# Loads ahead of the stores, rows in pieces, and the first matrices on ACT's queue

## The edit

Rows of a layer are loaded by 4 DMAs of 9 partitions in pieces of 512 columns instead of 9 DMAs of 4 partitions with whole rows of 4096. SP waits for the parameters ahead of the rows instead of behind them. The rows and taps of the second layers are issued ahead of all stores. The first matrices of the first mixing are loaded by ACT, behind its 14 copies of sets, and ACT makes the waits for the taps and for 8 stores that SP made.

```diff
+        def load_mix_on(queue, m, n):
+            src = mix_dram[m].rearrange("b (g i o) -> i b g o", g=GROUPS, i=CG)
+            for r in range(PH):
+                queue.dma_start(mixw[m][CG * r:CG * (r + 1)], src[:, bass.ds(PB * n, PB)]).then_inc(mix_loaded[m], 16)
...
             def load_rows(m):
-                for k in range(EXPERTS + 1):
-                    sp.dma_start(rows[m][k::CG, :], expert_rows[m][k]).then_inc(rows_loaded[m], 16)
+                for r in range(PH):
+                    into = rows[m][CG * r:CG * r + EXPERTS + 1, :].rearrange("k (n c) -> k n c", n=SETS)
+                    sp.dma_start(into, expert_rows[m][r].rearrange("n k c -> k n c")).then_inc(rows_loaded[m], 16)
...
-            load_rows(0)
             sp.wait_ge(par_loaded, 16)
+            load_rows(0)
             load_taps(0)
             load_x(0)
+            load_rows(1)
+            load_taps(1)
...
             for j in range(AHEAD):
                 store_agg(j)
-                if j == 1:
-                    load_rows(1)
-                if j == 9:
-                    load_taps(1)
                 if j == 11:
                     sp.wait_ge(diff_ready[0], PRODUCTS)
                     load_x(1)
-            sp.wait_ge(taps_ready, 1)
-            for j in range(SETS):
-                sp.wait_ge(agg_stored[j], 16)
-            load_mix(0, 0)
...
             for j in range(AHEAD):
                 take_agg(j)
+
+            act.wait_ge(taps_ready, 1)
+            for j in range(SETS):
+                act.wait_ge(agg_stored[j], 16)
+            load_mix_on(act, 0, 0)
...
     def expert_rows(w, eye):
         w = np.asarray(w)[..., 0].transpose(0, 2, 1)
-        return np.concatenate([w, eye[None]], axis=0).reshape(w.shape[0] + 1, 4, -1)
+        w = np.concatenate([w, eye[None]], axis=0).reshape(w.shape[0] + 1, 4, 8, -1)
+        return w.transpose(1, 2, 0, 3)
```

More of the change, by code:

```diff
@@ L189, in load_rows @@
             def load_rows(m):
-                for k in range(EXPERTS + 1):
-                    sp.dma_start(rows[m][k::CG, :], expert_rows[m][k]).then_inc(rows_loaded[m], 16)
+                for r in range(PH):
+                    into = rows[m][CG * r:CG * r + EXPERTS + 1, :].rearrange("k (n c) -> k n c", n=SETS)
+                    sp.dma_start(into, expert_rows[m][r].rearrange("n k c -> k n c")).then_inc(rows_loaded[m], 16)
             def columns_of(m, j):
                 return mix_dram[m].rearrange("b (r c) -> b r c", r=PH)[:, :, j * BANK:(j + 1) * BANK]
[L196 to L200, removed]
+            sp.wait_ge(par_loaded, 16)
             load_rows(0)
-            sp.wait_ge(par_loaded, 16)
             load_taps(0)
             load_x(0)
+            load_rows(1)
+            load_taps(1)
             def store_agg(j):
@@ L232, in step @@
                     sp.wait_ge(taps_ready, 2)
-                    load_mix(1, 0)
+                    load_mix_on(sp, 1, 0)
                 if has_back(i):
@@ L239, in step @@
                         sp.wait_ge(mix_done[1], PB * (i - 1))
-                        load_mix(1, i - 1)
+                        load_mix_on(sp, 1, i - 1)
                 if not (whole(i) and i + 2 >= PAIRS):
@@ L245, in step @@
                     sp.wait_ge(mix_done[0], PB * (i + 1))
-                    load_mix(0, i + 1)
+                    load_mix_on(sp, 0, i + 1)
             pipeline(sp, step)
@@ L333, in _ @@
             pe.wait_ge(att_t_ready, 1)
-            pe.wait_ge(rows_loaded[0], 16 * (EXPERTS + 1))
+            pe.wait_ge(rows_loaded[0], 16 * PH)
             aggregate(0, 0, half_of(0))
@@ L345, in _ @@
                 if j == SETS:
-                    pe.wait_ge(rows_loaded[1], 16 * (EXPERTS + 1))
+                    pe.wait_ge(rows_loaded[1], 16 * PH)
                 pe.wait_ge(agg_taken, j - 1)
```

## What the kernel has to compute

```python
x = x + conv1d(x, L0_weight, groups=4, taps=9, pad=4) + (cond @ L0_c_weight.T + fside)[:, :, None]
x = x + mixed(x, cond, L1)
x = x + conv1d(x, L2_weight, groups=4, taps=9, pad=4) + (cond @ L2_c_weight.T + fside)[:, :, None]
x = x + mixed(x, cond, L3)

def mixed(x, c, p):                       # 8 experts
    h = gelu(gelu(c @ p.W0 + p.b0) @ p.W1 + p.b1)
    att = softmax(h @ p.W2 + p.b2)        # (128, 8)
    agg_w = einsum('bk,koi->boi', att, p.weight)
    return einsum('boi,bih->boh', agg_w, x) + (att @ p.bias_k)[:, :, None]
```

## The kernel as it stood

| what | value |
| --- | --- |
| time, median of 3 runs | 2517.83 us (2517.56 to 2518.23) |
| the profiled execution: time / span | 2519.63 us / 2517.8 us |
| granted TensorE clock, mean | 0.985 |
| TensorE busy | 2474.5 us, 98% |
| VectorE (DVE) busy | 2127.3 us, 84% |
| ScalarE (ACT) busy | 1526.2 us, 61% |
| DMA | 357.24 MB, mean 142 GB/s |
| chain that ended last, by engine | PE 96%, DMA 2%, SPq 1% |

### Profiler output for the unedited kernel

The page is one execution under the profiler, slowest core; times in us unless marked ns, Lnnn a source line. Parts: engine busy times, 40 slices in busy tenths (PEclk is TensorE's granted clock), DMA queues, the critical chain, the costliest instruction groups (busy, mean ns, idle before and its releaser), DMA issues.

```text
span 2517.8 us, 99073 instructions
## 1 busy us (share of the span) xinstructions
PE 2474.5 (98%) x45240; PEld 1474.5 (59%) x45240; DVE 2127.3 (84%) x795; ACT 1526.2 (61%) x1117; POOL 19.0 (1%) x27
## 2 busy tenths in 40 slices
PE   7799999999999999999999999999999999999998
PEld 2344444445555555556666666666666666666665
DVE  4698898898898898898898898898898898898883
ACT  4466666666666666666666666666666666666664
POOL 1100000000000000000000000000000000000000
PEclk6899999999999999999999999999999999999999
DMA  8544444434434434434434434434434434434433
GB/s 262 201 127 153 138 125 153 138 125 152 139 125 152 140 125 150 141 125 150 142 125 149 143 125 148 144 125 147 144 125 146 146 125 146 146 125 144 147 94 119
DMA packets 186067, 357.24 MB, mean 142 GB/s; under 512 B 12770, under 2 KB 143850, under 8 KB 153194
## 3 DMA queue, kind: packets, MB, share of 16 engines
q1 hardware_dynamic: 185584, 355.12, 45.2%
q10 hardware_dynamic: 450, 1.61, 0.3%
HBM read 205.69 MB, written 150.99 MB: 142 GB/s over the span
## 4 chain that ended last, share of the span: by engine, by line
PE 96%; DMA 2%; SPq 1%; ACT 0%; DVE 0%; issue 0%; DVEq 0%
PE psum L353 61%; PE psum L419 35%; DMA diff<-expert_rows 1%; DMA xin<-x 1%; SPq L191 0%; DMA outb<-expert_rows 0%; PE psum L327 0%; ACT shared L532 0%; SPq L187 0%; DVE y L677 0%; SPq L209 0%; DVE diff L627 0%; PE psum L311 0%; DVE y L675 0%; ACT outb L583 0%
## 5 line engine op out<-in xcount | busy, mean ns | idle before, releaser
L353 PE MATMUL psum<-diff,prod_w 32*64 32x512 f32 x28672 | 1691.5, 588 | 2.9 <-ACT y L532 2.1
L353 PEld LDWEIGHTS psum<-diff,prod_w 32*64 32x64 f32 x28672 | 959.7, 131 | 633.8 <-issue 304.9
L627 DVE TENSOR_TENSOR diff<-xin 128x2052 f32<-128x2052 f32 x256 | 992.8, 3933 | 320.0 <-PE psum L353 288.3
L419 PE MATMUL psum<-y,mixw 32*64 32x512 f32 x16384 | 1030.4, 590 | 16.2 <-DVE y L677 16.2
L419 PEld LDWEIGHTS psum<-y,mixw 32*64 32x64 f32 x16384 | 578.7, 132 | 358.8 <-issue 186.9
L627 DVE TENSOR_TENSOR diff<-x 128x2055 f32<-128x2055 f32 x256 | 572.3, 2314 | 9.9 <-ACT x L596 9.9
L596 ACT ACTIVATE x<-psum,bias_now 128x2048 f32<-128x2048 f32 x128 | 252.6, 1974 | 204.5 <-PE psum L419 204.5
L583 ACT ACTIVATE outb<-psum,bias_now 128x2048 f32<-128x2048 f32 x128 | 251.9, 1968 | 200.4 <-PE psum L419 191.3
L548 ACT COPY shared<-psum 128x2048 f32<-128x2048 f32 x128 | 238.8, 1866 | 175.0 <-PE psum L353 175.0
L675 DVE TENSOR_TENSOR y<-y,shared 128x2048 f32<-128x2048 f32 x128 | 295.2, 2306 | 22.6 <-ACT y L559 22.6
L677 DVE TENSOR_TENSOR y<-y,shared 128x2048 f32<-128x2048 f32 x128 | 295.2, 2307 | 1.5 <-ACT y L561 1.5
(11 more groups left out here) (52 smaller groups left out, 64.4 us busy)
## 6 DMA issues: line engine op xcount, KB each, us to landing
xin<-x SPq DMA_DIRECT2D x128, 1024.0 KB, 6.9
out<-outb SPq DMA_DIRECT2D x128, 1024.0 KB, 4.8
mixw<-mix_dram SPq DMA_DIRECT2D x512, 128.0 KB, 5.6
mix_dram<-shared SPq DMA_DIRECT2D x8, 1024.0 KB, 11.6
mix_dram<-y SPq DMA_DIRECT2D x8, 1024.0 KB, 14.1
y<-experts ACTq DMA_DIRECT2D x2, 512.0 KB, 15.1
prod_w<-conv_w SPq DMA_DIRECT2D x4, 256.0 KB, 7.7
diff<-expert_rows SPq DMA_DIRECT2D x9, 64.0 KB
```

Source lines behind the costliest of these rows:

```text
L353: return pe.matmul(psum[cols, half, g, :], prod_w[v][at, kind, s, cols], moving, start=start, stop=stop, skip_group_check=True)
L419: mm = pe.matmul(psum[cols, half, r, :], mixw[m][at, b, g, cols], y[m][at, :, g, b, :], start=g == 0, stop=g == GROUPS - 1)
L627: nc.vector.tensor_tensor(into(kind), in0, in1, op).then_inc(diff_ready[v], 1)
```

## A guess before measuring

Data bounds the start, TensorE being busy 98% of the span: x landing near 65 instead of 78.4 us plus 12 us starts mixing near 77 instead of 90.54, so 2517.8 - 13.5 = 2504.3 us, range 2498 to 2511.

## On the chip

New time over old: 0.9986, so close to no change.

The changed kernel took 2514.62 us (median of 20 runs, 2512.64 to 2522.03), the kernel before 2519.26 us over its 20 runs (2517.56 to 2523.94). The ratio is 0.9986 with a 95% interval of 0.9979 to 0.9992: 3.5 us faster, 2.0 to 5.3 by the interval (the medians lie 4.6 us apart). The forecast was 2504.3 us, 2498 to 2511.

What follows compares the result with a forecast made beforehand.

Steps and rivals of the forecast that it cites:

- TensorE carries any gain of the start to the end: From first mixing to the end: the steady loop is untouched, TensorE busy 98% of the span, so all 13.5 us are kept.
- x would be issued about 10 us sooner and land near 65 us: Second pair of x, behind 12 stores: lands at about 65 instead of 78.4 us, so mixing starts near 77, 13.5 us gained.
- moving 1.4 MB out of the full stretch would empty it: Stretch where stores fill the queue: 1.4 MB leave it, so the x load, which took 14.17 us, lands a few us faster.
- the first rows would be there 3 us earlier, when the experts product ends: First aggregation, waiting until 20.85 us: rows in 2 KB pieces ahead of x arrive by the experts product's end, about 3 us.
- the second rows' wait costs 2 us: Inside the 9.30 us transfer: about 2 us of TensorE, removed by early loading; convolution starts about 5 us before 59.84 in all.
- the matrices on ACT's queue are no limit: First matrices, 9.40 us of issue on SP: on ACT they fit mostly into the 7.4 us before its first copy of sums.
- The way to a slower kernel: ACT: eighth store at 70 us, issues 9.40, copies 10 and 4; mixing near 94, about 2521 us; slower by over 0.2%: 0.05.

## Review

### Why the change gave 3.5 us and not 13.5

The main cause is that the full DMA engines, not the issues of SP, set when the second pair of x lands, and that landing sets when the first mixing starts. The change took issues off SP's queue, and the stores of the matrices, 1 MB each, drained as slowly as before. Between 38 us and x's landing the engines were full before (372 GB/s) and after (387 GB/s), and x landed at 77.0 us, or 74.1 in a second trace, instead of 78.4. With each store cut to half its bytes at all 128 partitions x had landed by 61.7 us, the first mixing started at 74.3 us and the kernel took 2503.9 us. With each cut to the same bytes on 64 partitions the engines stayed full, x landed at 71.2 us and the kernel took 2510.8 us.

Two traces of the changed kernel are used here: one of 2517.6 us, 3.0 us above the median, and a second of 2514.7 us, at the median. The second is the nearer to the measured times: x lands and the first mixing starts 4.3 us earlier than before.

The prediction was wrong in its size: 13.5 us were forecast, with a range down from 2511, and the direction alone came out.

- **That TensorE carries any gain of the start to the end: right.** Between the start of the first mixing and the end lie 2427.3 us before, 2426.7 us in both traces of the changed kernel, and 2426.3 us where the mixing started at 74.3 us; over all traces it is 2425.4 to 2427.6 us.
- **That x would be issued about 10 us sooner and land near 65 us: the step that failed.** It was issued at 60.0 us (57.2 in the second trace) instead of 62.75, and landed at 77.0 (74.1) instead of 78.4. I had counted 6.0 us of issuing rows and 4.9 us of issuing taps as time that SP would win. But the four stores ahead of x took 11.1 us in the changed kernel, with nothing left between them, and the two issues of x 3.9 us; with half the bytes in each store the two issues of x took 1.3 us. The long issues were the sign of a full queue, not work of SP. What counts is the volume in front: x landed when 22.4 MB had been moved before, 22.9 and 22.7 MB after. The same 21.1 MB, x included, are issued up to x in both programs; the change only reordered what stands ahead of it.
- **That moving 1.4 MB out of the full stretch would empty it: mis-sized.** The loads went out early, but there the engines were then busy all the time at 122 and 158 GB/s (8 to 14 and 14 to 20 us; 130 and 228 in the second trace), where the kernel before had run at 255 and 244. By 38 us only 0.4 to 1.3 MB more had been moved than before, worth 1 to 3.4 us at 387 GB/s; the rate behind 38 us rose by 4%, worth 1.6 us.
- **That the first rows would be there 3 us earlier, when the experts product ends: partly.** The first aggregation (the product that makes the first matrices) started at 20.1 us in one trace and 18.5 in another, instead of 21.0, and TensorE still stood 5.2 and 3.5 us for the rows behind the experts product, which itself ended at 14.9 us instead of 17.8. With the rows in their old form at the new places it started at 21.2 us, and the kernel took 2516.8 us.
- **That the second rows' wait costs 2 us: right, and worth nothing by itself.** The wait is gone, and the convolution starts 2.25 us (4.1 in the second trace) earlier, but TensorE then waits 12.4 (11.9) us for the mixing, as it waited 11.9 us before. The idle time moved into a later wait.
- **That the matrices on ACT's queue are no limit: right.** ACT gave 6.85 us to waits and issues, and its first copy of sums still came 0.87 us after TensorE. The way to a slower kernel, in which ACT waits until 70 us for the eighth store to land, did not come: ACT was issuing the matrices at 59.9 us, and for 4.4 us instead of the 9.4 assumed. (The sum for that way, 79.4 + 10 + 4, is 93.4 and not 94 us.) With the load of matrices back on SP the kernel took 2513.6 us, no difference that the intervals resolve.

That x moves when the volume ahead of it changes was shown by loading it behind the eighth store instead of the twelfth: VectorE no longer waited for it at 63.8 us. But then ACT waited 9.05 us for stores of the buffers that it reuses, the mixing started at 83.4 us, and the time was 2511.7 us. Inside a full stretch a transfer put forward pushes back the others, and the next wait takes most of the gain. Leaving the second rows out altogether gave 2512.6 us: they seem to fall mostly where no set of matrices was yet there to be stored.

One lever was not tried. The first mixing reads nothing of the second pair of x; it waits for x only because VectorE makes two differences of that pair before the two outputs that the mixing reads. ACT had copied the last sums for these outputs by 75.6 us, and the first output began at 84.6 us. With the outputs ahead of the differences the next limit would be the two late sets of matrices, whose copies wait for stores as well and ended at 81.5 and 84.0 us; an estimate from these rows is 5 to 8 us of the 89.1 us.

### What to carry to other kernels

Where a stretch has its DMA share at 1, count the volume up to the transfer that is waited for and divide by the rate: here x landed at 22.4 to 22.9 MB in three traces, and issues taken off the queue in front of it gave next to nothing. Take a DMA issue of several us as a hint of a full queue: the same 1 MB store was issued in 0.5 us with room and in up to 4.8 us without. Before moving a load forward, look at the DMA share and the rate of the stretch that it goes to: engines were full here at 122 GB/s, a third of their rate. What gave time was fewer bytes over all the partitions. And take the waits and the time from a profile near the median: two traces of the changed kernel differed by 2.9 us.

### What the runs showed of the hardware that was not expected

The same bytes took twice the engines' time on half the partitions. Whole stores of 128 partitions ran at 395 to 397 GB/s with the engines full (44 to 56 us of the changed kernel), stores of partitions 0 to 63, in the kernel with stores of half the batches, at 200 to 201 GB/s in the same stretch, also full. The Trainium skill, in "SBUF — State Buffer", section "Door 1: The DMA port swizzle", says that bandwidth depends on how many of 16 ports the partitions of a transfer reach, and that partitions 0 to 63 reach only 8; these runs agree, with a ratio of 0.51.

Loads of rows, which reach 9 partitions of a group of 32, went along with full engines at 109 to 130 GB/s between 8 and 14 us, in every kernel with rows in pieces (loads of experts, taps and x were under way beside them). By the ports of that section 9 such partitions reach 3 of 16; no run here loaded rows to other partitions, so that this is their cause was not tried.

Moving the matrices to a second issuing queue gave x and the stores no room. The Trainium skill, in "DMA: Bandwidth & Descriptors", section "Issuing engines are not separate DMA queues", says that all DMAs run on the same 16 engines whichever engine started them; the traces agree as far as they go, with x taking 14.3 and 14.2 us from its last issue in two traces beside ACT's loads and 13.4 us in one without them.
